# Earlier expert logarithms on ScalarE, and zero matmuls ahead of the key projection

### Which function is being tuned?

```python
x = x + tanh(g_xattn[0]) * _L0_xattn_ref(_layernorm(x), ctx_768, mask, g_norm, null_kv, Wq, Wkv, Wout, g_out)
x = x + tanh(g_ffn[0]) * _L0_ffn_ref(_layernorm(x), W, b, logits, u)

def _L0_xattn_ref(x, context, mask, g_norm, null_kv, Wq, Wkv, Wout, g_out):
    x = layer_norm(x, g_norm)
    q = x @ Wq
    k, v = jnp.split(context @ Wkv, 2, axis=-1)
    ...
    attn = jax.nn.softmax(sim, axis=-1)
    out = jnp.einsum('bhij,bhjd->bhid', attn, v)
    ...
    return layer_norm(out @ Wout, g_out)

def _L0_ffn_ref(x, W, b, logits, u):
    gumbel = -jnp.log(-jnp.log(u))
    idx = jnp.argmax(jax.nn.log_softmax(logits) + gumbel)
    return jnp.einsum('btd,de->bte', x, W[idx]) + b[idx]
```

### What does the change do?

The choice of the expert moves ahead on ScalarE: both logarithms of `u` come before the first split, the exponential after the first context split, the logarithm of its sum after the third. The maximum over the logits, which the exponential needs, becomes VectorE's first operation after the two memsets. TensorE, before its first wait for the key weights, multiplies zeros from `k_bd` twelve times (128 by 128 with 468 columns) into bank 0, as soon as the first memset is done; the first key group of the eight that use the banks writes bank 2, and the one that uses bank 0 starts anew.

```diff
+        WARM = 12
...
+            pe.wait_ge(s_kz, 1)
+            for _ in range(WARM):
+                pe.matmul(ps[:, 0, 0:3 * W2], k_bd[:, 0, 0, 0:P], k_bd[:, 0, 0:3, :], start=True, stop=True)
             for k in range(CC):
                 pe.wait_ge(s_ctx_lo, k + 1)
                 pe.wait_ge(s_wk_lo, k + 1)
...
+            act.wait_ge(s_route_in, 32)
+            act.activation(route[:, 2, :], route[:, 1, :], ACT.Ln).then_inc(s_ra, 1)
+            act.wait_ge(s_ra, 1)
+            act.activation(route[:, 3, :], route[:, 2, :], ACT.Ln, scale=-1.0).then_inc(s_ra, 1)
             for c in range(CC):
                 act.wait_ge(s_ctx_in[c], 16)
                 act.activation(ctx_hi[:, c, :], ctx_in[:, c, :], ACT.Copy).then_inc(s_ctx_hi, 1)
+                if c == 0:
+                    act.wait_ge(s_rd, 1)
+                    act.activation(route[:, 4, :], route[:, 0, :], ACT.Exp, bias=route[:, 8, 0:1],
+                                   accum_out=route[:, 9, 0:1]).then_inc(s_ra, 1)
+                if c == 2:
+                    act.wait_ge(s_ra, 3)
+                    act.activation(route[:, 9, 1:2], route[:, 9, 0:1], ACT.Ln).then_inc(s_ra, 1)
                 act.wait_ge(s_stage_in[c % 3], 16)
...
-            act.wait_ge(s_route_in, 32)
-            act.activation(route[:, 2, :], route[:, 1, :], ACT.Ln).then_inc(s_ra, 1)
...
-            act.activation(route[:, 9, 1:2], route[:, 9, 0:1], ACT.Ln).then_inc(s_ra, 1)
             act.wait_ge(s_const_in, 32)
             act.activation(tanh_g[:], gates[:], ACT.Tanh).then_inc(s_tanh, 1)
...
             dve.memset(k_bd[:, 1].bitcast(F32), 0.0).then_inc(s_kz, 1)
+            dve.wait_ge(s_route_in, 32)
+            dve.tensor_reduce(route[:, 8, 0:1], route[:, 0, :], AX.X, ALU.max, negate=True).then_inc(s_rd, 1)
             for c in range(CC):
...
-                if c == CC - 1:
-                    dve.wait_ge(s_route_in, 32)
-                    dve.tensor_reduce(route[:, 8, 0:1], route[:, 0, :], AX.X, ALU.max, negate=True).then_inc(s_rd, 1)
```

### What does the profiler show before the change?

One profiled execution on the slowest core, in us unless ns is written; L12 is line 12 of the kernel. 1 busy time (PEld: TensorE's weight loads), 2 busy tenths in 40 slices (PEclk: granted clock), 3 DMA queues, 4 the chain that ended last, 5 costly groups with the idle time before them and its releaser, 6 DMA issues.

```text
span 754.3 us, 11667 instructions
## 1 busy us (share of the span) xinstructions
PE 734.3 (97%) x3946; PEld 581.0 (77%) x3946; DVE 542.8 (72%) x1022; ACT 304.8 (40%) x524; POOL 269.2 (36%) x247
## 2 busy tenths in 40 slices
PE   5899999999999999999999999999999999999996
PEld 5887777777877787777777787778777778778765
DVE  4856877886579765887479865888569865587565
ACT  5634444543235442544335432544335423434331
POOL 2102434354233432344233533344333432244313
PEclk9999999999999999999999999999999999999999
DMA  7772340200122002100012002020020001000102
GB/s 225 241 248 100 102 148 18 68 16 24 42 72 64 8 28 83 47 34 22 28 74 76 5 31 83 17 63 22 14 83 25 0 36 64 29 0 16 70 5 79
DMA packets 29247, 45.50 MB, mean 60 GB/s; under 512 B 10641, under 2 KB 10657, under 8 KB 29225
## 3 DMA queue, kind: packets, MB, share of 16 engines
q1 hardware_dynamic: 28933, 44.87, 17.8%
q0 software_dynamic: 288, 0.35, 0.2%
q10 hardware_dynamic: 4, 0.00, 0.0%
HBM read 31.77 MB, written 13.43 MB: 60 GB/s over the span
## 4 chain that ended last, share of the span: by engine, by line
PE 92%; DVE 3%; ACT 2%; DMA 1%; issue 1%; POOL 0%; SPq 0%; ACTq 0%; DVEq 0%
PE ps L479 25%; PE ps L481 24%; PE ps L480 24%; PE ps L562 8%; PE ps L596 7%; PE ps L488 2%; PE ps L540 2%; DMA stage<-in_L_xattn_Wkv 1%; DVE row L967 0%; DVE row L960 0%; DVE y_stat L1104 0%; POOL prob L1196 0%; ACT p_t L785 0%; DVE z_stat L972 0%; ACT o_hi L800 0%
## 5 line engine op out<-in xcount | busy, mean ns | idle before, releaser
L1196 POOL TENSOR_TENSOR prob<-prob,s_top 128x624 f32<-128x624 f32 x63 | 93.3, 1481 | 295.7 <-DVE s_top L1094 295.7
L1205 POOL TENSOR_TENSOR prob<-prob,s_rcp 128x624 f32<-128x624 f32 x63 | 82.8, 1314 | 126.6 <-DVE s_rcp L1042 126.6
L770 ACT ACTIVATE q_hi<-ps 128x512 fp32r<-128x512 f32 x64 | 38.1, 596 | 164.2 <-PE ps L481 164.2
L479 PE MATMUL ps<-wo_hi,o_hi 128*128 128x512 f32 x252 | 104.3, 414 | 0.0
L479 PE MATMUL ps<-xt_hi,wq_hi 128*128 (+1 forms) x256 | 103.0, 402 | 0.0
L481 PE MATMUL ps<-xt_lo,wq_hi 128*128 (+1 forms) x256 | 100.5, 392 | 0.0
L480 PE MATMUL ps<-xt_hi,wq_lo 128*128 (+1 forms) x256 | 100.0, 390 | 0.0
L481 PE MATMUL ps<-wo_lo,o_hi 128*128 128x512 f32 x252 | 99.5, 395 | 0.0
L480 PE MATMUL ps<-wo_hi,o_lo 128*128 128x512 f32 x252 | 99.5, 395 | 0.0
L1005 DVE TENSOR_TENSOR prob<-ps,mask_bias 128x312 f32<-128x312 f32 x128 | 61.1, 477 | 38.0 <-PE ps L481 37.7
L1081 DVE TENSOR_TENSOR o_lo<-ps,o_hi 128x512 fp32r<-128x512 f32 x63 | 43.5, 690 | 42.6 <-ACT o_hi L800 42.6
(11 more groups left out here) (129 smaller groups left out, 1508.1 us busy)
## 6 DMA issues: line engine op xcount, KB each, us to landing
xin<-in_x SPq DMA_DIRECT2D x32, 256.0 KB, 3.1
x_res<-in_x SPq DMA_DIRECT2D x8, 1024.0 KB, 5.1
out<-row SPq DMA_DIRECT2D x30, 256.0 KB, 2.0
stage<-in_L_xattn_Wkv SPq DMA_DIRECT2D x6, 512.0 KB, 6.5
k_dram<-k_st SPq DMA_DIRECT2D x8, 308.0 KB, 4.6
k_raw<-k_dram SPq DMA_DIRECT2D x16, 154.0 KB, 2.7
v_sb<-v_dram SPq DMA_DIRECT2D x16, 154.0 KB
stage<-in_L_xattn_Wq SPq DMA_DIRECT2D x4, 512.0 KB, 4.8
```

Source lines behind the costliest of these rows:

```text
L479: pe.matmul(out_ap, a_hi, b_hi, start=(first and n == 0), stop=False)
L770: act.activation(q_hi[:], ps[:, WORK, :], ACT.Copy).then_inc(s_q_hi, 1)
L1196: pool.tensor_tensor(prob[:, i, :, :], prob[:, i, :, :], spread(s_top[:]), ALU.subtract)\
L1205: pool.tensor_tensor(prob[:, i, :, :], prob[:, i, :, :], spread(s_rcp[:]), ALU.mult)\
```

### What were the times without the change?

| what | us |
|---|---|
| time, median of 3 runs (755.33 to 755.79) | 755.5 |
| span of the profiled execution | 754.3 |
| TensorE busy in it | 734.3 (97%) |
| VectorE busy | 542.8 (72%) |
| ScalarE busy | 304.8 (40%) |
| ScalarE, four table loads at 15.43, 17.19, 18.90 and 20.41 | 1.28 each |
| VectorE, two memsets of `k_bd` with zeros, at 1.08 and 2.39 | 1.10 each |
| last matmul of the keys ends | 35.2 |

### Did it help?

New time over old: 0.9935, so faster.

The changed kernel takes 750.91 us (median of 4 runs, 750.78 to 753.57) beside 755.64 us for the kernel before in the same comparison; the ratio is 0.9935 with a 95% interval of 0.9909 to 0.9962. That is 4.7 us less. The span of the profiled execution went from 754.3 to 749.0 us.

What follows compares the result with a forecast made beforehand. The prediction took TensorE, busy 97% of the span, as the bound, and counted 3.8 us plus up to 1.8 us, less about 1.3 us for query weights' loads: 751.5 us, 8 times in 10 between 749.9 and 753.8 us.

Steps and rivals of the forecast that it cites:

- slow stretch: TensorE after the first-pass pause: 13 matmuls at granted clock 0.51, forecast to go, 13 times 0.12 or 1.5 us.
- The table loads fit into ScalarE's waits: ScalarE: exponential fits into 2.67 us and last logarithm into most of 1.67 us of waiting for weights.
- The pause of 2.33 us and the slow stretch behind it, together 3.8 us, go: TensorE after the first key pass: an earlier ScalarE copy removes 2.33 us idle and 1.5 us at slow clock.
- The zeros bring up to 1.8 us: TensorE's first key pass: zero matmuls may raise the clock, 2.0 us at most, some lost; counted as up to 1.8.
- the 17 of the sum: First key pass on TensorE: 17 early matmuls 0.26 us apart, forecast to gain 17 times 0.12 or 2.0 us at most.
- About 1.3 us are lost because the query weights' loads must come forward while the DMA engines are busy: Query weights' loads: about 1.3 us taken off, with DMA engines already 76 to 90% busy in two stretches.
- The way to slower: the small routing reads land near 9 us: Routing reads behind big loads: first split from 7.08 to about 12 us, time about 757.1; slower by over 0.2%: 0.04.

### Why was the prediction right, and where its reason fell short?

The kernel was forecast at 751.5 us, between 749.9 and 753.8, and measured 750.9 us, against 755.6 us before. **The main cause is ScalarE's order of work.** Routing, with four table loads of 1.28 us, stood between its third key split and its first value split. VectorE, which splits the operands that TensorE needs for the queries, stood 3.49 us for the routing's last logarithm and then 1.27 us for the value split. With the routing moved into times in which ScalarE waited for weights, the value split started at 16.79 instead of 21.81 us, both waits of VectorE were gone, and its last split ahead of the queries ended at 39.59 instead of 44.13 us. TensorE had come 1.03 us behind that split; without its pause and slow stretch it followed at once, so the first query matmul came 5.4 us earlier, and all behind it took as long as before. Moving the routing alone, without the zero matmuls, took 750.96 us on a chip where the whole change took 750.64 and the kernel before 755.49 us.

- *The table loads fit into ScalarE's waits.* Right, if tightly. The exponential went ahead of the first key split, which still waited 0.21 us for its weights, and the last logarithm ahead of the third, which waited 0.18 us. The value split was forecast near 17 us and came at 16.79 us, the first copy near 18.5 us and came at 17.75 us.
- *The pause of 2.33 us and the slow stretch behind it, together 3.8 us, go.* They went: 26 matmuls ran where 13 had run, and the ninth group followed at once. But as a price this step was wrong in kind, since it counted TensorE's time alone. Filling the same pause with matmuls by zeros, with the routing left late, also kept the clock full, and the 1.5 us of the slow stretch did not come back: the kernel took 755.74 us beside 755.72 us. The 2.33 us of the pause were not tested by themselves; the trace of the kernel before bounds them, as VectorE's row ended only 1.03 us before TensorE needed it. The forecast never named that row. Its sum held because the routing held both engines, and that the 3.8 us of TensorE lie near VectorE's 4.5 us is luck.
- *The zeros bring up to 1.8 us.* This term was mis-sized: the medians differ by 0.3 us (750.96 against 750.64 us, within the uncertainty), and the zeros alone gave 755.93 us beside 755.72. The forecast itself said that the third weights arrive at the same time whatever TensorE does. At full clock TensorE waited 0.84 us for the third split, and the ninth group started at 19.19 us with the zeros and at 19.24 us without, where 12 matmuls were slow and not the 17 of the sum. What was left could not show either: VectorE's row, and not TensorE, held the queries.
- *About 1.3 us are lost because the query weights' loads must come forward while the DMA engines are busy.* Over-sized. The split of the last query weights moved from 38.67 to 34.13 us, 4.5 us earlier, as much as VectorE's row, while the DMA engines were at a share of 1.01 from 23.30 to 26.70 us. The last load could follow since it is issued when VectorE has freed its buffer (at 29.69 instead of 34.47 us). The forecast of 751.5 us, 4.0 us below the kernel before, holds about 1.5 us for the zeros beside the 3.8 us and takes 1.3 us off for the loads; neither showed, and the two errors cancelled by luck.
- *The way to slower: the small routing reads land near 9 us.* They did not. The first logarithm started at 3.37 us, after 0.55 us of waiting for them.

The cause is confirmed from its other side. Putting back one logarithm with its table load, 1.5 us of ScalarE, took 752.73 us, 1.8 us above the 750.91 us of the whole change (measured in another comparison); the spans differ by 1.5 us. TensorE's pause was then only 0.45 us, but it waited 1.67 us for VectorE's last split ahead of the queries, and VectorE had waited 1.24 us for the value split.

What stays open is whether the zeros are worth a few tenths of a microsecond; a difference of 0.3 us is smaller than these runs can tell. Nor was VectorE's wait for the logarithm tested apart from its wait for the value split, or its maximum over the logits (0.14 us), which the change moves too. In single executions the third weights were split between 13.30 and 14.42 us, which moves the whole start by more than that.

### What carries over to other kernels?

When an engine waits, look at who else waits for the same thing before the wait is priced: here TensorE's idle time was plain in the profile, but a second row of work, on VectorE, hung on the same late ScalarE and had only 1 us to spare. A side computation with table loads belongs into the waits of its engine for data, if it fits there, and not between two links of a chain that other engines follow. Warming TensorE's clock ahead of a stage gained nothing that could be measured here, where the stage ended by the arrival of its data and another engine held the next one.

### What did the runs show of the hardware?

- The granted clock of the profile and the spacing of matmuls can disagree. In the kernel before, 17 matmuls took 4.40 us from 8.60 us on, 0.26 us apart, with a granted clock of 1.00 in the records, while after the pause 13 in 3.40 us, 0.26 us apart too, stand beside 0.51. With the same work per matmul, 0.26 us is the spacing at the lower of the two levels (1.2 GHz), 0.14 us that at the upper (2.4 GHz). In this case the spacing is what to read. The Trainium skill, "TensorE: Matmul & The Clock Gate", section "Seeing it yourself", warns that on trn2 the trace's events of the clock have been seen to be unreliable; this trace agrees.
- After the zeros TensorE was idle for 1.42 us, and its next matmuls came 0.14 us apart: the clock was kept. After 2.33 us of idle time (the kernel before) and 3.93 us (the zeros alone) they came 0.26 us apart.
- A table load cost ScalarE 1.28 us and little else. Four of them with the small operations of the routing and Tanh filled 15.43 to 21.81 us, 6.4 us in all. The Trainium skill, "ScalarE: Activation LUTs", section "What ACT_TABLE_LOAD costs", gives 1.283 us for the load, with which this trace agrees, and 2.66 us for every switch with a drain behind it; an estimate by that page would be 4 times 2.66 = 10.6 us, and the measured 6.4 us shows no such drain.
